# Graph layer and masked attention in fp32: order of GpSimd's last powers, of some block transposes, and a last output in halves

**Profiler page.** How to read it: one execution, slowest core, us unless ns; L and a number is a source line. 1 busy time by engine, 2 the same in 40 slices (tenths; PEclk the granted TensorE clock), 3 DMA queues, 4 the chain that set the end, 5 groups by cost and what they waited for, 6 DMA issues and landing times.

```text
span 875.5 us, 11428 instructions
## 1 busy us (share of the span) xinstructions
PE 849.7 (97%) x3894; PEld 711.2 (81%) x3894; DVE 531.2 (61%) x1025; ACT 253.4 (29%) x507; POOL 52.2 (6%) x47
## 2 busy tenths in 40 slices
PE   4898999999999999999999999999999999999998
PEld 4786888888888888888899978887888788887886
DVE  2885533345577777777545386656663766656674
ACT  1544422234232222222212122312222222312242
POOL 0675000000000000000000000000000000000000
PEclk8999999999999999999999999999999999999999
DMA  9960004000377777765200365515555355515571
GB/s 343 387 231 0 1 1 155 1 0 0 50 144 134 134 140 144 140 136 107 89 9 0 68 125 121 119 50 121 121 120 121 68 120 122 117 54 120 121 121 48
DMA packets 166259, 91.95 MB, mean 105 GB/s; under 512 B 135889, under 2 KB 135889, under 8 KB 164177
## 3 DMA queue, kind: packets, MB, share of 16 engines
q1 hardware_dynamic: 166224, 91.51, 45.7%
HBM read 66.33 MB, written 8.39 MB: 85 GB/s over the span
## 4 chain that ended last, share of the span: by engine, by line
PE 81%; DVE 7%; DMA 4%; SPq 3%; issue 2%; ACT 1%; POOL 1%; DVEq 0%; ACTq 0%; POOLq 0%
PE bank L244 26%; PE bank L246 26%; PE bank L245 26%; SPq L255 3%; DVE P_T L831 2%; DMA S<-in_adj 2%; DVE prob L1115 1%; ACT prob L752 1%; DVE ring_lo L836 1%; DMA P_blk<-prob 1%; DMA prob<-in_adj 1%; PE bank L468 1%; POOL H L1251 1%; DVE junk L1120 1%; PE bank L376 1%
## 5 line engine op out<-in xcount | busy, mean ns | idle before, releaser
L244 PE MATMUL bank<-G_hi,ring_hi 128*128 128x512 f32 x256 | 101.9, 398 | 2.3 <-DVE G_lo L896 2.3
L244 PE MATMUL bank<-V,ring_hi 128*128 128x512 f32 x256 | 100.4, 392 | 3.8 <-DVE ring_lo L836 3.8
L244 PE MATMUL bank<-U,ring_hi 128*128 128x512 f32 x256 | 101.3, 396 | 0.2 <-DVE ring_lo L820 0.2
L246 PE MATMUL bank<-U,ring_lo 128*128 128x512 f32 x256 | 99.9, 390 | 0.0
L246 PE MATMUL bank<-G_hi,ring_lo 128*128 128x512 f32 x256 | 99.8, 390 | 0.0
L245 PE MATMUL bank<-U,ring_hi 128*128 128x512 f32 x256 | 99.7, 390 | 0.0
L246 PE MATMUL bank<-V,ring_lo 128*128 128x512 f32 x256 | 99.7, 389 | 0.0
L245 PE MATMUL bank<-G_lo,ring_hi 128*128 128x512 f32 x256 | 99.7, 389 | 0.0
L245 PE MATMUL bank<-V,ring_hi 128*128 128x512 f32 x256 | 99.6, 389 | 0.0
L246 PE MATMUL bank<-HT,q_T 128*128 128x512 f32 x256 | 99.6, 389 | 0.0
L245 PE MATMUL bank<-HT,q_T 128*128 128x512 f32 x256 | 99.6, 389 | 0.0
(11 more groups left out here) (126 smaller groups left out, 1420.7 us busy)
## 6 DMA issues: line engine op xcount, KB each, us to landing
S<-in_adj SPq DMA_DIRECT2D x16, 1024.0 KB, 14.6
A_blk<-in_adj SPq DMA_DIRECT2D x64, 256.0 KB, 4.6
prob<-in_adj SPq DMA_DIRECT2D x16, 1024.0 KB, 4.8
P_blk<-prob SPq DMA_DIRECT2D x60, 256.0 KB, 6.9
H<-in_x SPq DMA_DIRECT2D x4, 1024.0 KB, 14.8
x_in<-in_x SPq DMA_DIRECT2D x16, 256.0 KB, 2.6
x_scratch<-x_out SPq DMA_DIRECT2D x16, 256.0 KB, 2.1
x_in<-x_scratch SPq DMA_DIRECT2D x16, 256.0 KB, 2.7
```

Source lines behind the costliest of these rows:

```text
L244: nc.tensor.matmul(pe_out, hi_l, hi_r, start=first, stop=False)
L246: return nc.tensor.matmul(pe_out, lo_l, hi_r, start=False, stop=last)
```

**Timings so far.**

| | before |
|---|---|
| median of three runs | 878.35 us |
| profiled execution, its own time | 877.3 us |
| its span in the profile | 875.5 us |
| TensorE (PE) busy | 849.7 us, 97% |
| VectorE (DVE) busy | 531.2 us, 61% |
| ScalarE (ACT) busy | 253.4 us, 29% |
| GpSimd (POOL) busy | 52.2 us, 6% |
| share of TensorE in the chain of waits | 81% |
| granted TensorE clock, mean | 0.995 |

**Computes.**

```python
def adjacent_mat(adj):
    adj = adj + eye(N)
    deg = sum(adj, axis=1)
    dinv = where(deg > 0, deg ** -0.5, 0.0)
    return dinv[:, None] * adj * dinv[None, :]

h = maximum(layernorm(x), 0)
x = x + (adj @ adjacent_mat((adj + adj.T) * 0.5)) @ h     # graph layer
h = maximum(layernorm(x), 0)
q, k, v = h @ W_q.T + b_q, h @ W_k.T + b_k, h @ W_v.T + b_v
z = (q @ k.T) / sqrt(512) * adj
z = where(z == 0, -10000, z)
out = x + maximum(softmax(z, axis=1) @ v, 0)
```

**Modification.** On GpSimd the two powers of the last group stand between the centrings of its four tiles; on VectorE the last four statistics are taken from step 34 instead of 38. In the last stage VectorE makes the first tile's block transposes ahead of the scores of tile 1, with ScalarE's exponentials in two pairs; the first two transposes of each group's last tile are made in the tile before it, ahead of two scores where there are such. The last tile's activation, addition and store are made in two halves.

```diff
 # SyncE: the last store
-            for t in range(NT - 3, NT):
+            for t in range(NT - 3, NT - 1):
                 rows_out(t, t % 2)
+            for n in range(2):
+                half = slice(n * D // 2, (n + 1) * D // 2)
+                sp.wait_ge(out_ready, NT + n)
+                sp.dma_start(out[(NT - 1) * P:NT * P, half], x_out[:, 1, half]).then_inc(out_stored[1], 16)
...
 # ScalarE, phase3
                 p_hi(t, 1)
+                if first_group and r == 0:
+                    p_hi(0, 2)
+                    exps(1, 1, range(0, 2))
+                    p_hi(0, 3)
+                    exps(1, 1, range(2, NQ))
+                    return
...
-            relu(NT - 1, 1)
+            relu_half(0)
+            relu_half(1)
 # VectorE
-            STATS_AT = (8, 20, 30, 38)
+            STATS_AT = (8, 20, 30, 34)
...
                 if begin:
+                    p_blocks(0, 0, 0)
+                    p_blocks(0, 1, 0)
+                    p_lo(0, 0)
                     score(1, 1, 2)
+                    p_lo(0, 1)
+                    p_blocks(0, 2, 0)
                     score(1, 1, 3)
                     row_max(1, 1)
-                p_blocks(t, 0, j)
-                p_blocks(t, 1, j)
+                    p_blocks(0, 3, 0)
+                    row_sum(0, 0)
+                    p_lo(0, 2)
+                    score(2, 0, 0)
+                    p_lo(0, 3)
+                    score(2, 0, 1)
+                    return
+
+                if r < QT - 1:
+                    p_blocks(t, 0, j)
+                    p_blocks(t, 1, j)
                 p_lo(t, 0)
                 p_blocks(t, 2, j)
                 p_lo(t, 1)
                 p_blocks(t, 3, j)
                 row_sum(t, j)
-                if begin:
-                    p_lo(0, 2)
-                    score(2, 0, 0)
-                    p_lo(0, 3)
-                    score(2, 0, 1)
-                    return
...
                     q_lo(g + 1, range(1, DT))
                     p_lo(t, 2)
                     p_lo(t, 3)
+                    p_blocks(t + 1, 0, 1 - j)
+                    p_blocks(t + 1, 1, 1 - j)
                     score(t + 2, j, 0)
                     score(t + 2, j, 1)
...
                 else:
                     p_lo(t, 2)
                     p_lo(t, 3)
+                    if r == QT - 2:
+                        p_blocks(t + 1, 0, 1 - j)
+                        p_blocks(t + 1, 1, 1 - j)
...
-            finish(NT - 1, 1)
+            finish_half(0)
+            finish_half(1)
 # GpSimd
-            for g in range(NQ):
+            for g in range(NQ - 1):
                 for t in range(QT * g, QT * g + QT):
                     centred(t)
                 rstd_first(g)
                 degree_pow(g)
+
+            centred(NT - 4)
+            rstd_first(NQ - 1)
+            centred(NT - 3)
+            centred(NT - 2)
+            degree_pow(NQ - 1)
+            centred(NT - 1)
```

More of the change, by code:

```diff
@@ L354, in _ @@
                 blocks(t, t % 2)
-            for t in range(NT - 3, NT):
+            for t in range(NT - 3, NT - 1):
                 rows_out(t, t % 2)
+            for n in range(2):
+                half = slice(n * D // 2, (n + 1) * D // 2)
+                sp.wait_ge(out_ready, NT + n)
+                sp.dma_start(out[(NT - 1) * P:NT * P, half], x_out[:, 1, half]).then_inc(out_stored[1], 16)
             for j in range(2):
-                sp.wait_ge(out_stored[j], 16 * NT // 2)
+                sp.wait_ge(out_stored[j], 8 * NT + 16 * j)
         @block.tensor
@@ L746, in q_hi, with exps @@
                                          bias=qbias[:, a:a + 1]).then_inc(qt_hi, 1)
-            def exps(t, j):
+            def exps(t, j, parts=range(NQ)):
                 act.wait_ge(nmax_ready, t + 1)
-                for b in range(NQ):
+                for b in parts:
                     part = prob[j][:, b * D:(b + 1) * D]
@@ L794, in _, with relu_half @@
                 phase3(QT - 1, r, False, True)
-            relu(NT - 1, 1)
+            def relu_half(n):
+                half = slice(n * D // 2, (n + 1) * D // 2)
+                act.wait_ge(ring_used, RING3 + NQ * NT)
+                act.wait_ge(rinv_ready, NT)
+                act.wait_ge(out_stored[1], 8 * (NT - 2))
+                nc.scalar.activation(x_out[:, 1, half], Y[1][:, half], ACT.Relu, scale=rinv[:, 1:2]).then_inc(relu_ready, 1)
+            relu_half(0)
+            relu_half(1)
         @block.vector
@@ L1230, in _, with finish_half @@
                 phase3(QT - 1, r, False, True)
-            finish(NT - 1, 1)
+            def finish_half(n):
+                half = slice(n * D // 2, (n + 1) * D // 2)
+                dve.wait_ge(relu_ready, NT + n)
+                dve.wait_ge(x1_in[1], 8 * NT)
+                nc.vector.tensor_tensor(x_out[:, 1, half], x_out[:, 1, half], x_in[:, 1, half], ALU.add).then_inc(out_ready, 1)
+            finish_half(0)
+            finish_half(1)
         @block.gpsimd
```

**Outcome.** About level: a run takes 0.49% less time than it did.

The changed kernel takes 874.83 us, the median of six runs (872.30 to 875.87), against 878.77 us before in the runs beside it. The ratio is 0.9951 with a 95% interval of 0.9933 to 0.9969, so the gain is 0.5%, and the interval in time runs from 2.7 to 5.9 us.

The account below looks back on a forecast made before the run. TensorE, busy for nearly the whole span, was taken to bound the kernel, so only its gaps could be won. Terms -2.0 + 0.3 - 1.8 - 0.2 = -3.7 us gave 874.7 us, range 873.2 to 877.0.

Parts of the forecast that it names:

- two block transposes of each group's last row tile: Each group's last tile: two transposes leave the chain behind two scores, three remaining waits for softmax products vanish, -1.8 us.
- The second cause is GpSimd: Last G_lo group: one centring moves behind the last power, statistics come earlier, scale 2 to 3 us sooner; counted -2.0 us.
- the fear that four more statistics would delay VectorE's additions: Last G_lo group: four statistics among VectorE's additions may cost TensorE some tenths; in the slower case, some 3 us.
- The step that failed is the first tile: First tile: the 1.7 us wait goes, but tile 1's blocks land some 0.3 us later; +0.3 us for two gaps.
- its way to a slower kernel: Statistics stall additions some 3 us and tile 1's blocks land 1.5 us later: about 879.5 us; chance of slower 0.05.
- the output by halves: Output's tail: activation and addition overlap by halves, but two stores are issued one after the other; -0.2 us.

**Why the prediction was right in the sum and wrong in two of its terms.**

The forecast was 874.7 us, with a range of 873.2 to 877.0; the changed kernel took 874.83 us, against 878.77 before. The direction and the sum were right, but that the sum came so close is luck: two terms were too small in opposite directions.

The main cause of the gain is that two block transposes of each group's last row tile are now made in the tile before it, for the most part ahead of two scores instead of behind them. It was forecast at 1.8 us. With that move alone the kernel took 875.66 us against 879.26, ratio 0.9963 (0.9951 to 0.9976), and between the same two matmuls its trace is 3.07 us shorter. The mechanism was right: the pair of transposes, 2.06 us, left a chain that ran from the scores to TensorE's next operand, and the waits at those tiles vanished. The term was mis-sized because it summed the idle column of the profile. Matmuls are drawn 0.39 us long but start every 0.23, so the idle column counts from a point later than the missed start; and the first matmul after a wait is longer. Three gaps of 0.81, 0.51 and 0.48 us idle cost 1.11, 0.81 and 0.78 us of starts, and two delays of 0.17 and 0.20 us had no idle time at all. The Trainium skill (Perfetto Trace Analysis, Identifying the Most-Contended Engine) warns that the busy share of matmuls is not a good measure of how close a kernel is to roofline, because pipelined matmuls look smaller in the trace. The traces agree that busy time misleads, by that 1.8 against 3.07, but here a matmul is drawn longer, 0.39 us, than its step of 0.23.

The second cause is GpSimd. Both powers, on which the scale of the last group of features depends, stood behind four centrings; with one centring moved behind them and the statistics taken earlier, TensorE had its last scaled features 1.98 us sooner, forecast at 2.0. This term was right, and the fear that four more statistics would delay VectorE's additions did not come true: TensorE's wait for those additions was 1.1 us in both traces. Neither half does it alone. With GpSimd's order but late statistics the power waited for its input and TensorE still waited 2.03 us; with early statistics but the old order it waited 2.32, as the 2.3 before. Together the wait is 0.39.

The step that failed is the first tile: its block transposes were moved ahead of two scores of tile 1, and this was counted at 0.3 us of loss. The forecast said rightly that the landing of tile 1's blocks decides and that TensorE, early at first, would only wait later. But it put the delay on tile 1's exponentials, and it did not count what the new order makes VectorE wait for. Tile 0's blocks are issued just behind a 1 MB row of adj and land 12.4 to 14.6 us after that row's issue. In the old order VectorE spent that time on tile 1's scores. In the new one it stands idle before the transposes, for 1.45 to 2.8 us, with two scores of tile 1 behind them. Tile 1's blocks go into the buffer that these transposes read, so they are issued only behind the last of them, 0.03 us after its end, and land 19.1 to 19.4 us after tile 0's. The exponentials follow the same idle time, and tile 1's first one ends only 0.2 to 0.3 us before that transpose. The forecast did name a landing of tile 1's blocks 1.5 us later, but as one half of its way to a slower kernel (which adds up to 879.2 us by its figures, where it says 879.5); in three of four traces the landing was 1.3 to 2.3 us later.

The Trainium skill (DMA: Bandwidth & Descriptors, Issuing engines are not separate DMA queues) says that transfers run on the same 16 engines and interleave, whichever engine issued them. All of these were issued by SyncE; from the issue of the first to the landing of the last, tile 0's four blocks behind the row took 12.0 to 14.3 us, and tile 1's four, issued 6.4 us or more after a row, 9.8 to 10.1. That the row makes the difference was not tested by itself.

So moving the first tile's transposes cost 0.4 us in one execution and 1.3 to 2.3 us in three others, two of them with half of GpSimd's part undone, by the landing alone. With the first tile put back the kernel took 872.42 us, ratio 0.9929 (0.9912 to 0.9945), against 0.9951 for the whole change. With only the wait for tile 0's blocks taken away, transfers and order kept, it took 872.47 us, while the changed kernel beside it took 874.87. Each of the two points to about 2 us of loss by the medians; the intervals of the ratios overlap, so the size is less certain than the sign. The sign shows in every trace: from the first scores of tile 1 to the products of tile 2 TensorE takes 67.9 to 68.2 us in the old order and 68.3 to 71.0 in the new one. Part of the loss can be the clock: in one trace TensorE came back from its wait at tile 1 at half clock, which cost 1.6 us, and eight of the 16 executions of the changed kernel had a mean granted clock of 0.994 or less, against one of the eight with the first tile put back or with its wait taken away.

The last part, the output by halves, was forecast at 0.2 us. From the start of the last matmul to the end of the span the old tail takes 4.34 us and the new one 4.04, so 0.3 us. The terms as measured, 2.0 for GpSimd, 3.1 for the groups' last tiles, 0.3 for the halves, less about 2 for the first tile, make 3.4 us; the medians differ by 3.9. The rest lies within the interval of 2.7 to 5.9 us.

**What to carry to other kernels.**

Size a gap on TensorE by the starts of the matmuls around it, not by its idle column: here each gap cost about 0.3 us more than it showed. Before moving work ahead on an engine that runs in order, look up when its input lands, not only when the engine is free: what it then waits for holds up everything written behind it, and every transfer that waits for the same buffer. A gain at one wait is worth only what the next landing leaves of it, so follow the stage to the transfer that ends last.

**What the runs showed of the hardware.**

After a wait TensorE sometimes came back at half clock. After a wait of 1.93 us the granted clock was 0.50 from 542 to 545 us in one trace of the changed kernel, which cost 1.6 us; after 2.03 us it was 0.50 at the start of the last features in the trace with the last statistics taken late; after 2.31 us in the kernel before, after 2.32 us with GpSimd's old order, and after 1.65 and 1.84 us, it stayed at 1.00. So in these traces the length of the wait alone does not tell. The rows of the kernel with late statistics (stretch, us, busy time and count of PE, PEld, DVE, ACT and POOL, granted clock, DMA share, GB/s):

```profile
80.00:81.00 1.00, 1.00 (x4) 0.80 (x3) 0.72 (x2) 0.00 (x0) 0.00 (x0) 0.50 0.00 0
81.00:82.00 1.00, 1.00 (x4) 0.81 (x3) 0.00 (x0) 0.00 (x0) 0.00 (x0) 0.50 0.00 0
```

The Trainium skill (TensorE: Matmul & The Clock Gate, Part 1) gives this clock gate two states, 1.2 and 2.4 GHz, and these rows agree: 0.50 or 1.00. It goes with differences between single executions. The two traces with such a stretch have a mean granted clock of 0.994, the other six 0.995 or 0.996. In 23 executions of the kernel before, the four at 0.992 took 880.09 to 880.68 us, the nine at 0.994 878.40 to 879.52, and the seven at 0.995 or 0.996 876.99 to 877.73. By this mean, slower stretches are common in the kernel before as well; where they fall in those executions is not shown. In the changed kernel the clock orders the times less well: in ten later executions two at 0.998 took 873.04 and 874.68 us and one at 0.993 took 874.41. There the landing of tile 0's blocks differs from one execution to the next as well.
